# Linear attention on one core: four batches combined two steps earlier, and the later half's row scaling reworked

## The chip, the cores and the metric

The kernel runs on one core of a Trainium2 chip. The metric is the device time of one launch in microseconds; the figure quoted for a kernel is the median of its runs.

## What is computed

The reference is a chain of six sublayers on `x` of 8 batches of 512 tokens, 128 wide: two sparse feed-forward layers (8 experts) around a softmax attention, then two sparse feed-forward layers (16 experts, top 2, capacity) around a linear attention. Each sublayer reads a layer norm of `x` and adds to `x`. The change lies in the linear attention and in what its neighbours hand to it and take from it:

```python
x = x + 0.5 * _L1_ffn_ref(_layernorm(x, axis=-1), ...)   # its combine is carried into the next stage
x = x + _L1_attn_ref(_layernorm(x, axis=-1), L1_attn_Wq, L1_attn_Wk, L1_attn_Wv, L1_attn_Wo)
x = x + 0.5 * _L1_ffn_ref(_layernorm(x, axis=-1), ...)   # its routing is done under the stage

q = _feature_map((x @ Wq.T).reshape(b, n, H, HD))        # elu(a) + 1
k = _feature_map((x @ Wk.T).reshape(b, n, H, HD))
kv = jnp.einsum('bnhd,bnhm->bhdm', k, v)                 # per batch and head
out = numerator / (denominator + EPS)
```

## The kernel before

Tokens lie in 32 tiles of 128, four tiles to a batch (`GT = 4`, `NG = 8` batches). `X` stays in SBUF for the whole program. Each engine runs a program written out by hand, in order, and semaphores join the five programs; there is no scheduler. The stage of interest is `linear`, present in the programs of POOL (L756), ScalarE (L1116), TensorE (L1588) and VectorE (L2224).

The stage runs as a software pipeline of steps `i = 0 … 8`. In step `i`, VectorE does:

- `by_head(i)` (L2250): masks the key-value sums out of PSUM. TensorE's `numerators(i)` (L1627, matmuls of L1633) waits for it.
- For batches four to seven, two steps ahead: `gather` twice (L1719, eight operations of L1725) adds the two gated expert outputs of the preceding feed-forward layer to `X`, and `lin_moments` (L2228) forms mean, minus mean and variance for the layer norm of that batch.
- `divide(i)` (L2256), which waits for `numerators(i)`, then `features(i+1)` (L2236), which waits for ScalarE's exponentials.
- `choose(i-1)` (L2275): the two best experts of batch `i-1` from the router's logits.
- `residual(i)` (L2267): adds the output projection of batch `i` to `X`, then `lin_moments(i)` for the next layer's norm.
- `place(i-1)` (L1787): the slots of batch `i-1` in the experts' buffers, the last operation being the cast of L1800.

A layer norm is finished on two other engines. POOL's `deviation_of` (L759) turns the variance into an inverse deviation in five operations (L762 to L766), and ScalarE centres the rows in one pass (`centre`, L1119, with the operand minus mean) and multiplies them by the inverse deviation in a second (`scale`, L1126). For the batch entering the stage the results go to `XS` (`front_centre`, `front_scale`); for the batch leaving it they go to `XR` (`batch_centre`, `batch_scale`, L1174 to L1178), and TensorE turns those rows (`turn_rows`, L1652) for the router's logits. The first four batches enter with an inverse deviation made by VectorE in the preceding layer (`inverse_deviation`, L1734, twelve operations) and one pass on ScalarE (`front_single`, L906) whose operands are minus mean times inverse deviation as bias and the inverse deviation as scale.

POOL sends the rows of each batch to the experts' buffers: `dispatch(r)` (L768) issues eight indirect DMAs (L704), four in each half, once `place(r)` has given the slots and ScalarE's `second_rows(r)` the copies. In step `i`, POOL's program holds: half of `dispatch(i-2)`, the inverse deviation of the entering batch `i+2`, the other half, the inverse deviation of the leaving batch `i`. The next feed-forward layer loads rows only when all sends have landed (L626).

Expert outputs come back through `YC`, two buffers: `load_outputs` (L464) for batch `b` waits until batch `b-2` has been combined.

Of the kernel before, what the change touches and what calls it, by code (L numbers as in the profile page):

```python
# [15 lines left out]
D = 128  # L16
# [3 lines left out]
GT = SEQ // P  # L20
# [43 lines left out]

XCHUNKS = NG
LRANK = 192
ROUTER = E0 + GT * E0
RING = 4
XRING = 8
# [65 lines left out]
def build(nc, x_in, cst_in, w_in, ex0_in, ex1_in, out):  # L135
# [5 lines left out]
    with ctx:  # L141
# [335 lines left out]
        def batch(n):  # L477
            return 0 <= n < NG
# [214 lines left out]
        def _(pool):  # L693
# [62 lines left out]
            def linear(L):  # L756
                f = ffn_of(L + 1)

                def deviation_of(b, s_in, s_out, n):  # L759
                    a = [LN[:, k, b * GT:b * GT + GT] for k in range(12)]  # L760
                    pool.wait_ge(s_in, n)
                    chain(pool.tensor_tensor(a[9], a[6], a[7], ALU.pow))  # L762
                    chain(pool.tensor_tensor(a[10], a[9], a[9], ALU.mult))
                    chain(pool.tensor_tensor(a[11], a[10], a[6], ALU.mult))
                    chain(pool.tensor_scalar(a[10], a[11], -0.5, 1.5, ALU.mult, ALU.add))
                    pool.tensor_tensor(a[1], a[9], a[10], ALU.mult).then_inc(s_out, 1)  # L766

                def dispatch(r, half):  # L768
                    pool.wait_ge(s_row, NG * f + r + 1)
                    pool.wait_ge(s_slot, NG * f + r + 1)  # L770
                    for j in range(2 * half, 2 * half + 2):
                        t = r * GT + j
                        for k in range(2):
                            send(L + 1, t, k)

                pool.wait_ge(s_cleared2, 16 * E1)
                for i in range(NG + 2):
                    if batch(i - 2):
                        dispatch(i - 2, 0)
                    if batch(i + 2) and i + 2 >= FRONTS:  # L780
                        deviation_of(i + 2, s_l1v, s_l1d, i + 3 - FRONTS)
                    if batch(i - 2):
                        dispatch(i - 2, 1)
                    if batch(i):
                        deviation_of(i, s_l2v, s_l2d, i + 1)

            def attention(L):
# [117 lines left out]
        def _(act):  # L905
# [210 lines left out]
            def linear(L):  # L1116
# [9 lines left out]
                def scale(rows, b, s_mid, s_in, s_out, n):  # L1126
                    act.wait_ge(s_mid, n)
                    act.wait_ge(s_in, n)
                    for j in range(GT):
                        t = b * GT + j  # L1130
                        ins = act.activation(rows[:, j, 0:D], rows[:, j, 0:D], ACT.Identity, scale=RSTD[:, t:t + 1])
                    ins.then_inc(s_out, 1)
# [42 lines left out]
                    centre(XR[:, 0, r * GT:r * GT + GT], r, s_l2v, s_l2m, r + 1)  # L1175

                def batch_scale(r):
                    scale(XR[:, 0, r * GT:r * GT + GT], r, s_l2m, s_l2d, s_l2x, r + 1)  # L1178

                def batch_rows(r):  # L1180
                    act.wait_ge(s_l2t, r + 1)
# [11 lines left out]
                exps(0)  # L1193
                front_rows(1)
                for i in range(NG + 1):
                    if batch(i - 1):
                        batch_centre(i - 1)
                    if batch(i + 1):
                        negative_parts(i + 1)
                    if batch(i - 1):  # L1200
                        batch_scale(i - 1)
                    if batch(i + 1):
                        exps(i + 1)
                    if batch(i - 1):
                        batch_rows(i - 1)
                    if batch(i + 2):
                        front_centre(i + 2)
                    if batch(i):
                        out_rows(i)
                    if batch(i + 2):  # L1210
                        front_scale(i + 2)
                    if batch(i - 1):
                        second_rows(i - 1)
                    if batch(i + 2):
                        front_rows(i + 2)
# [494 lines left out]
        def _(dve):  # L1710
# [513 lines left out]
            def linear(L):  # L2224
# [42 lines left out]
                def residual(b):  # L2267
                    xb = X[:, b * GT:b * GT + GT, :]
                    dve.wait_ge(s_lo2, b + 1)
                    dve.tensor_tensor(xb, bank(7).rearrange("p (a b) -> p a b", a=GT), xb, ALU.add)\  # L2270
                       .then_inc(s_lres, 1)
                    dve.wait_ge(s_lres, b + 1)
                    lin_moments(b, s_l2v)

                def choose(r):  # L2275
                    n = NG * f + r + 1
# [8 lines left out]
                for i in range(NG + 1):  # L2285
                    if batch(i):
                        by_head(i)
                    if batch(i + 2) and i + 2 >= FRONTS:
                        gather(f - 1, i + 2, 0)
                        gather(f - 1, i + 2, 1)  # L2290
                        lin_moments(i + 2, s_l1v)
                    if batch(i):
                        divide(i)
                    if batch(i + 1):
                        features(i + 1)
                    if batch(i - 1):
                        choose(i - 1)
                    if batch(i):
                        residual(i)
                    if batch(i - 1):  # L2300
                        place(i - 1, E, bank(4, LRANK, LRANK + GT * E), NG * f + i)

# [68 lines left out]
```

## Time and profile before

| what | value |
|---|---|
| median of three runs | 1545.36 us (1541.81 to 1554.27) |
| the profiled execution's own time | 1548.12 us |
| its span, first to last instruction | 1546.3 us |
| mean granted TensorE clock | 0.913 of full speed |
| busy over the span: PE, VectorE, ScalarE, POOL | 1207.0, 833.2, 728.9, 727.6 us |

The profiled execution is one run; its own time is 2.8 us above the median, and 1.8 us of it lie outside its span. All times inside the program are counted from the span's start. The stage takes from about 1214 us to 1365 us; it is a tenth of the span, and the page's shares for the whole program say little of it. Steps are counted here from the start of one `by_head` to the next. A granted clock of 1.0 is 2.4 GHz and 0.5 is 1.2 GHz, the two levels.

### The profile page before, as it was taken

How to read it: one execution, taken by the hardware profiler on the slowest of the kernel's cores; microseconds unless marked ns; L12 is line 12 of the kernel's file. 1: busy time of each engine (PE TensorE's matmuls, PEld its weight loads, DVE VectorE, ACT ScalarE, POOL GpSimd, SP SyncE). 2: the span in 40 equal slices, each digit the busy share in tenths (PEclk: the TensorE clock that was granted, in tenths of full speed). 3: DMA queues.
4: the chain of work that ended last, by engine and by line, in shares of the span. 5: the costliest groups of instructions: out<-in, count | busy, mean ns of one | idle time of the engine just before them, and what ended most of it. 6: DMA issues, size and time to landing. Idle time of an engine off the chain costs nothing.

```text
span 1546.3 us, 23348 instructions
## 1 busy us (share of the span) xinstructions
PE 1207.0 (78%) x7329; PEld 799.4 (52%) x7329; DVE 833.2 (54%) x2723; ACT 728.9 (47%) x1494; POOL 727.6 (47%) x968
## 2 busy tenths in 40 slices
PE   3227999789999999999629977716999777559994
PEld 2216988422232322322229966614888656448884
DVE  6541155678898999888222545351214677512124
ACT  3213444267677767677414534322444466324341
POOL 3567445222233435524544465653554257635543
PEclk9999999789999999999859999857999987679997
DMA  9144788744355343241047865333557321135586
GB/s 283 40 147 141 208 248 248 207 133 125 103 147 151 100 134 115 82 140 36 19 143 206 244 192 175 112 116 113 172 174 249 94 77 68 38 107 169 161 248 201
DMA packets 164073, 226.83 MB, mean 147 GB/s; under 512 B 20656, under 2 KB 123440, under 8 KB 163952
## 3 DMA queue, kind: packets, MB, share of 16 engines
q1 hardware_dynamic: 119152, 174.05, 38.6%
q0 software_dynamic: 18304, 37.65, 7.1%
q10 hardware_dynamic: 26496, 13.64, 3.0%
q8 instruction: 60, 0.98, 0.3%
q14 instruction: 61, 0.50, 0.1%
HBM read 152.81 MB, written 72.20 MB: 146 GB/s over the span
## 4 chain that ended last, share of the span: by engine, by line
PE 52%; DVE 15%; issue 13%; DMA 7%; POOL 3%; SPq 3%; another core or an unknown queue 3%; ACT 3%; ACTq 0%; POOLq 0%; DVEq 0%
PE PS L1338 16%; PE PS L1328 15%; PE PS L1437 5%; PE PS L1460 5%; DVE arena L2120 5%; DMA arena<-experts 3%; PE PS L1318 2%; PE PS L1445 2%; PE PS L1423 1%; POOL dispatched L890 1%; ACT arena L1058 1%; DVE BST L1715 1%; DVE X L1725 1%; POOL dispatched L704 1%
## 5 line engine op out<-in xcount | busy, mean ns | idle before, releaser
L730 POOL DMA_INDIRECT expert_out<-arena x316 | 304.5, 964 | 350.6 <-issue 243.0
L964 ACT ACTIVATE arena<-PS,arena 128x256 f32<-128x256 f32 (+1 forms) x568 | 265.8, 498 | 410.3 <-PE PS L1328 346.0
L1058 ACT ACTIVATE arena<-PS 128x512 f32<-128x512 f32 x512 | 286.3, 596 | 127.8 <-PE PS L1437 121.7
L1338 PEld LDWEIGHTS PS<-arena 128*128 128x128 f32 x2528 | 311.9, 196 | 31.6 <-issue 17.8
L1328 PE MATMUL PS<-arena 128*128 128x256 f32 (+1 forms) x1136 | 312.7, 418 | 19.0 <-DMA arena<-experts 11.9
L1338 PE MATMUL PS<-arena 128*128 128x128 f32 x2528 | 315.8, 280 | 14.6 <-DVE arena L1992 7.4
L2120 DVE TENSOR_REDUCE arena<-PS 128x2 f32<-128x1024 f32 x256 | 302.8, 1219 | 23.3 <-PE PS L1447 21.8
L1992 DVE TENSOR_TENSOR arena<-PS,arena 128x256 f32<-128x256 f32 (+1 forms) x142 | 64.6, 455 | 410.1 <-PE PS L1338 313.8
L1328 PEld LDWEIGHTS PS<-arena 128*128 128x128 f32 x1136 | 210.8, 196 | 72.1 <-DMA arena<-experts 13.6
L704 POOL DMA_INDIRECT dispatched<-arena x192 | 185.4, 966 | 104.8 <-issue 59.6
L1437 PE MATMUL PS<-arena 96*128 96x512 bf16 x512 | 172.7, 390 | 12.4 <-ACT arena L1058 6.8
L1460 PE MATMUL PS<-arena 128*9 128x512 f32 x1024 | 134.2, 597 | 2.5 <-ACT arena L1065 1.7
L1437 PEld LDWEIGHTS PS<-arena 96*128 96x128 bf16 x512 | 45.2, 99 | 166.7 <-ACT arena L1058 138.6
L1318 PE MATMUL PS<-CST,arena 128*128 128x128 f32 x316 | 61.1, 285 | 79.6 <-DMA arena<-dispatched 59.7
L890 POOL DMA_INDIRECT dispatched<-arena x64 | 62.6, 978 | 106.7 <-DVE arena L2120 94.8
L1982 DVE COPY arena<-PS 128x256 f32<-128x256 f32 (+1 forms) x142 | 63.6, 448 | 62.1 <-PE PS L1318 54.8
L1445 PE MATMUL PS<-arena 64*128 64x512 bf16 x256 | 84.2, 397 | 12.4 <-DVE arena L2120 7.9
L1447 PE MATMUL PS<-arena 64*128 64x512 bf16 x256 | 84.3, 398 | 0.0
L1318 PEld LDWEIGHTS PS<-CST,arena 128*128 128x128 f32 x316 | 40.0, 147 | 84.6 <-issue 45.4
L1725 DVE SCALAR_TENSOR_TENSOR X<-YC,GATE,X 128x128 f32<-128x128 f32 x256 | 73.7, 351 | 14.0 <-DMA YC<-expert_out 11.4
L920 ACT ACTIVATE arena<-X,LN 128x128 f32<-128x128 f32 x64 | 26.4, 483 | 80.0 <-DVE LN L1746 56.3
L1445 PEld LDWEIGHTS PS<-arena 64*128 64x128 bf16 x256 | 17.7, 94 | 77.1 <-DVE arena L2120 39.6
(258 smaller groups left out, 1231.7 us busy)
## 6 DMA issues: line engine op xcount, KB each, us to landing
arena<-experts SPq DMA_DIRECT2D x142, 578.0 KB
qk_products<-arena SPq DMA_DIRECT2D x48, 384.0 KB
arena<-qk_products SPq DMA_DIRECT2D x64, 288.0 KB
arena<-dispatched SPq DMA_DIRECT2D x110, 129.0 KB
dispatched<-FILL SPq DMA_DIRECT2D x32, 322.5 KB
YC<-expert_out ACTq DMA_DIRECT2D x40, 256.0 KB
arena<-qk_products SPq DMA_DIRECT2D x64, 128.0 KB
arena<-dispatched SPq DMA_DIRECT2D x32, 193.5 KB
```

The costliest lines, as they stand in the source:

```text
L704: pool.indirect_dma_start(buffer_of(L), bass.IndirectOffsetOnAxis(ap=SLOT[:, k, t:t + 1], axis=0), XR[:, k, t, :], None).then_inc(s_first ...
L730: pool.indirect_dma_start(YK, bass.IndirectOffsetOnAxis(ap=ID[:, s:s + 1], axis=0), YS[:, s, :], None).then_inc(s_yo[r], 16)
L964: act.activation(HT[:, tau % PAIR, q, 0:S * P], hidden_chunk(S, q), func, bias=WE[:, r, 2 * DFF + q:2 * DFF + q + 1]).then_inc(s_g, 1)
L1058: act.activation(PT[:, G % 2, j, k, :], bank(4 + k % 2), ACT.Exp, scale=float(1.0 / np.sqrt(HD))).then_inc(s_exp, 1)
L1318: mm = pe.transpose(bank(4, P * s, P * s + P), XP[:, r, s, 0:D], ident)
L1328: pe.matmul(hidden_chunk(size(f, tau), q), WE[:, r, q * P:q * P + P], XPT[:, tau % PAIR, 0:N], start=True, stop=True).then_inc(s_h, 1)
L1338: mm = pe.matmul(bank(6, P * s, P * s + P), HT[:, tau % PAIR, q, P * s:P * s + P], WE[:, r, DFF + q * D:DFF + q * D + D], start=(q == 0), ...
L1437: pe.matmul(bank(4 + k % 2), KS[0:STACK, G % QK_RING, j, P * k:P * k + P], QS[0:STACK, G % QK_RING, j, :], start=True, stop=True).then_inc ...
L1445: pe.matmul(bank(2 * w), QS[0:HALF, r, head, P * a:P * a + P], KS[0:HALF, r, head, :], start=True, stop=True)
L1460: mm = pe.matmul(bank(6)[32 * j:32 * j + HD + 1, :], VA[:, G // 4 % V_RING * GT + k, G % 4 * 4 + j, :], PT[:, G % 2, j, k, :], start=(k == ...
L1725: ins = dve.scalar_tensor_tensor(out=X[:, t, :], in0=YC[:, b % 2, k, j, :], scalar=GATE[:, k, t:t + 1], in1=X[:, t, :], op0=ALU.mult, op1= ...
L2120: dve.tensor_reduce(MX[:, G % 2, head:4:2, a], PS[:, 1024 * w:1024 * w + 1024].rearrange("p (a b) -> p a b", a=2), AX_X, ALU.max).then_inc ...
```

## The change

Three edits, all in the linear stage.

1. VectorE's `gather` and `lin_moments` of batches four to seven stand in steps 0 to 3, four batches ahead, where they stood in steps 2 to 5. POOL's inverse deviation of those batches moves in its program with them. ScalarE's `front_centre` and `front_scale` stay where they were. The loads of batches six and seven into `YC` wait for the combining of batches four and five and may so start earlier.
2. For the leaving batches four to seven (`TURNS = 4` and above), VectorE's `residual` runs `moments` and the twelve operations of `inverse_deviation` in place of `lin_moments`, and signals `s_l2d` itself. POOL's five operations for these batches are gone.
3. For the same batches, ScalarE's `batch_centre` is gone and `batch_scale` is one pass of four operations with both operands, in the place where the second pass stood.

```diff
+TURNS = NG // 2
@@ POOL, linear
-                    if batch(i + 2) and i + 2 >= FRONTS:
-                        deviation_of(i + 2, s_l1v, s_l1d, i + 3 - FRONTS)
+                    if batch(i + FRONTS):
+                        deviation_of(i + FRONTS, s_l1v, s_l1d, i + 1)
...
-                    if batch(i):
+                    if i < TURNS:
                         deviation_of(i, s_l2v, s_l2d, i + 1)
@@ ScalarE, linear
                 def batch_scale(r):
-                    scale(XR[:, 0, r * GT:r * GT + GT], r, s_l2m, s_l2d, s_l2x, r + 1)
+                    if r < TURNS:
+                        scale(XR[:, 0, r * GT:r * GT + GT], r, s_l2m, s_l2d, s_l2x, r + 1)
+                    else:
+                        act.wait_ge(s_l2d, r + 1)
+                        for t in range(r * GT, r * GT + GT):
+                            ins = act.activation(XR[:, 0, t, 0:D], X[:, t, :], ACT.Identity,
+                                                 bias=LN[:, 8, t:t + 1], scale=RSTD[:, t:t + 1])
+                        ins.then_inc(s_l2x, 1)
...
-                    if batch(i - 1):
+                    if 0 <= i - 1 < TURNS:
                         batch_centre(i - 1)
@@ VectorE, linear
-                    lin_moments(b, s_l2v)
+                    if b < TURNS:
+                        lin_moments(b, s_l2v)
+                    else:
+                        moments(b)
+                        inverse_deviation(b, s_l2d)
...
-                    if batch(i + 2) and i + 2 >= FRONTS:
-                        gather(f - 1, i + 2, 0)
-                        gather(f - 1, i + 2, 1)
-                        lin_moments(i + 2, s_l1v)
+                    if batch(i + FRONTS):
+                        gather(f - 1, i + FRONTS, 0)
+                        gather(f - 1, i + FRONTS, 1)
+                        lin_moments(i + FRONTS, s_l1v)
```

Line numbers of the changed kernel are one to eight higher. VectorE, step 6, before: the residual of batch 6, its moments, `place(5)` and `by_head(7)`.

```order
L2270 TENSOR_TENSOR X<-PS,X 128x512
L1715 BN_STATS BST<-X 128x6 x4
L2232 BN_AGGR LN<-BST 128x2 x4
L2233 TENSOR_SCALAR LN<-LN 128x4
L2234 TENSOR_SCALAR LN<-LN 128x4
L1790 TENSOR_TENSOR arena<-PS,CST 128x64
L1797 TENSOR_TENSOR arena<-arena 128x128
L1799 TENSOR_REDUCE arena<-arena 128x2x4
L1800 CAST arena<-arena 128x2x4
L2252 TENSOR_TENSOR arena<-PS,CST 128x128
L2253 TENSOR_SCALAR arena<-CST,PS 128x16
```

After, the same place from the end of the inverse deviation on; ahead of these rows stand the residual (L2278), `moments` and the deviation's first eight operations.

```order
L1749 TENSOR_TENSOR LN<-LN 128x4
L1750 SCALAR_TENSOR_TENSOR LN<-LN 128x4
L1752 SCALAR_TENSOR_TENSOR LN<-LN 128x4
L1754 SCALAR_TENSOR_TENSOR LN<-LN 128x4
L1798 TENSOR_TENSOR arena<-PS,CST 128x64
L1805 TENSOR_TENSOR arena<-arena 128x128
L1807 TENSOR_REDUCE arena<-arena 128x2x4
L1808 CAST arena<-arena 128x2x4
L2260 TENSOR_TENSOR arena<-PS,CST 128x128
L2261 TENSOR_SCALAR arena<-CST,PS 128x16
```

Between the variance and `place(5)` (L1790, now L1798) stood two operations, and twelve stand there now; `place(5)` and `by_head(7)` come behind them. ScalarE, the turn of the steps that handles the leaving batch 5, before: from the entering batch's rows copied (L1149) to the leaving batch's turned rows copied (L1184).

```order
L1149 ACTIVATE XT<-PS 128x512
L1123 ACTIVATE arena<-X,LN 128x128 x4
L1157 ACTIVATE arena<-PS 128x512
L1161 ACTIVATE arena<-PS 128x4x128
L1162 ACTIVATE arena<-PS 128x512
L1131 ACTIVATE arena<-arena,LN 128x128 x4
L1167 ACTIVATE arena<-arena 128x512
L1168 ACTIVATE arena<-arena 128x512
L1184 ACTIVATE XT<-PS 128x512
```

After:

```order
L1150 ACTIVATE XT<-PS 128x512
L1158 ACTIVATE arena<-PS 128x512
L1162 ACTIVATE arena<-PS 128x4x128
L1163 ACTIVATE arena<-PS 128x512
L1184 ACTIVATE arena<-X,LN 128x128 x4
L1168 ACTIVATE arena<-arena 128x512
L1169 ACTIVATE arena<-arena 128x512
L1192 ACTIVATE XT<-PS 128x512
```

The four centring operations (L1123) ahead of the copies for query and key are gone; the four scaling operations between these copies and the exponentials (L1167, now L1168) take `X` and two columns of `LN`. POOL, the end of the stage, before: from the deviation of batch 6 to the last sends.

```order
L766 TENSOR_TENSOR LN<-LN 128x4
L704 DMA dispatched<-arena 69632x129 x8
L762 TENSOR_TENSOR LN<-LN 128x4
L763 TENSOR_TENSOR LN<-LN 128x4
L764 TENSOR_TENSOR LN<-LN 128x4
L765 TENSOR_SCALAR LN<-LN 128x4
L766 TENSOR_TENSOR LN<-LN 128x4
L704 DMA dispatched<-arena 69632x129 x16
```

After, the same place: the last deviation that is left, that of batch 3, and all sends behind it.

```order
L705 DMA dispatched<-arena 69632x129 x4
L763 TENSOR_TENSOR LN<-LN 128x4
L764 TENSOR_TENSOR LN<-LN 128x4
L765 TENSOR_TENSOR LN<-LN 128x4
L766 TENSOR_SCALAR LN<-LN 128x4
L767 TENSOR_TENSOR LN<-LN 128x4
L705 DMA dispatched<-arena 69632x129 x48
L731 DMA expert_out<-arena 10752x128 x80
```

Six blocks of five operations are gone from between the sends, and the last 48 sends (batches two to seven) follow each other, each batch's with its own waits for slots and rows.

## Rows read from the trace of the kernel before

**Rows 1.** One line, L704: count, ns min/median/max, first and last start
```profile
L704 POOL DMA_INDIRECT dispatched<-arena x64: 954/958/1088, 1253.0 to 1362.9; - x64
```

**Rows 2.** The chain that ended last, at the stage end: start us, us
```profile
1365.27 2.72 DMA arena<-dispatched
```

**Rows 3.** Timeline of POOL: start us, us, line, operation, count, idle before
```profile
1266.97 1.22 POOL L762 TENSOR_TENSOR LN<-LN 128x4 f32<-128x4 f32 x1
...
1304.14 0.97 POOL L704 DMA_INDIRECT dispatched<-arena  x1 [0.30 <-issue]
1305.14 1.05 POOL L762 TENSOR_TENSOR LN<-LN 128x4 f32<-128x4 f32 x1
...
1307.82 1.06 POOL L704 DMA_INDIRECT dispatched<-arena  x1 [0.52 <-issue]
...
1343.82 1.07 POOL L704 DMA_INDIRECT dispatched<-arena  x1 [0.52 <-issue]
```

**Rows 4.** Stretches, steps 0, 4, 6: us, five engines busy, clock, DMA, GB/s
```profile
1225.48:1237.18 11.70, 8.70 (x43) 6.51 (x43) 5.20 (x18) 5.56 (x11) 0.00 (x0) 0.85 0.01 2
1280.18:1296.45 16.27, 12.22 (x59) 10.22 (x59) 12.38 (x62) 9.86 (x26) 12.49 (x19) 0.71 0.11 38
1312.89:1328.51 15.62, 9.27 (x55) 7.91 (x53) 8.75 (x44) 7.01 (x18) 10.21 (x14) 0.87 0.12 38
```

**Rows 5.** Timeline of VectorE, steps 0 to 7
```profile
1230.85 0.23 DVE L2260 TENSOR_SCALAR arena<-PS 128x64 f32<-128x64 f32 x1 [4.93 <-PE PS L1633]
...
1240.83 0.22 DVE L2260 TENSOR_SCALAR arena<-PS 128x64 f32<-128x64 f32 x1 [3.22 <-PE PS L1633]
...
1265.51 2.31 DVE L1725 SCALAR_TENSOR_TENSOR X<-YC,GATE,X 128x128 f32<-128x128 f32 x8
...
1269.17 0.17 DVE L2233 TENSOR_SCALAR LN<-LN 128x4 f32<-128x4 f32 x1
1269.25 0.16 DVE L2234 TENSOR_SCALAR LN<-LN 128x4 f32<-128x4 f32 x1
...
1296.65 0.23 DVE L2253 TENSOR_SCALAR arena<-CST,PS 128x16 f32<-128x16 f32 x1
...
1313.09 0.23 DVE L2253 TENSOR_SCALAR arena<-CST,PS 128x16 f32<-128x16 f32 x1
...
1325.33 0.69 DVE L2270 TENSOR_TENSOR X<-PS,X 128x512 f32<-128x512 f32 x1 [2.25 <-remote]
...
1328.71 0.23 DVE L2253 TENSOR_SCALAR arena<-CST,PS 128x16 f32<-128x16 f32 x1
...
1338.78 0.69 DVE L2270 TENSOR_TENSOR X<-PS,X 128x512 f32<-128x512 f32 x1 [0.94 <-PE PS L1648]
...
1341.95 0.17 DVE L1800 CAST arena<-arena 128x8 uint32<-128x8 f32 x1
```

**Rows 6.** Timeline of TensorE, steps 5 to 7
```profile
1301.28 1.14 PE L1633 MATMUL PS<-arena 128*128 128x144 f32 x8
...
1315.15 1.14 PE L1633 MATMUL PS<-arena 128*128 128x144 f32 x8
...
1321.40 2.07 PE L1648 MATMUL PS<-WT,arena 128*128 128x128 f32 x8 [0.69 <-ACT arena L1172]
...
1328.99 2.29 PE L1633 MATMUL PS<-arena 128*128 128x144 f32 x8 [3.93 <-DVE arena L2253]
```

**Rows 7.** Timeline of SyncE: load of batch 5 of the expert outputs
```profile
1216.97 0.91 SPq L471 DMA_DIRECT2D YC<-expert_out  x2
```

**Rows 8.** Timeline of VectorE, before the stage: one inverse deviation, first, last
```profile
1217.74 0.17 DVE L1738 TENSOR_SCALAR LN<-LN 128x4 f32<-128x4 f32 x1
...
1219.92 0.16 DVE L1746 SCALAR_TENSOR_TENSOR LN<-LN 128x4 f32<-128x4 f32 x1
```

**Rows 9.** Timeline of ScalarE: scaling in one pass, then with one operand
```profile
1245.74 1.64 ACT L912 ACTIVATE XS<-X,LN 128x128 f32<-128x128 f32 x4
...
1302.45 1.27 ACT L1131 ACTIVATE arena<-arena,LN 128x128 f32<-128x128 f32 x4
```


## The prediction

> **What bounds the kernel now.** I read the stage from its end. The sends of POOL come first: all 64 indirect DMAs of the stage start between 1253.0 and 1362.9 us and take 0.96 us each [rows 1]. The chain that ended last then shows the next layer's row loads, at 1365.27, which wait for all of them [rows 2]. So the stage ends when POOL has issued its last send, and in a stretch of 110 us POOL seems to be the pace. The reader is to see next what stands between the sends. In POOL's timeline a send starts 1.26 us after another (0.96 and 0.30 of issue); from 1304.14 to 1307.82 one inverse deviation lies between two sends and costs 3.68 - 1.26 = 2.42 us [rows 3].
>
> What feeds POOL comes third. The last 16 sends (batches 6 and 7) start at 1343.82 [rows 3]; the slots of batch 6 are cast at 1341.95 and ready at 1342.12 [rows 5]. POOL is therefore only 1.7 us behind its input there. The slots come out of the steps of the other four engines, and the table by stretch gives the length of these: 11.7 us in step 0, 16.3 in step 4, 15.6 in step 6 [rows 4]. In step 0 VectorE is busy for 5.2 us, in step 4 for 12.4 of 16.3. No engine fills a step; a serial chain through ScalarE, TensorE and VectorE does, and the last thing to ask is where in that chain each edit falls. Numbers below are against the profiled execution (its own time 1548.12, span 1546.3); since that run is 2.76 above the median of the runs shown, the forecast is the median, 1545.36, plus the sum.
>
> **Part 1, batches combined earlier.** One such block on VectorE is eight operations of `gather` in 2.31 us and the moments behind them, 1265.51 to 1269.41, or 3.9 us [rows 5]. Put into step 0 it falls into a wait of 4.93 us for `numerators`, and into step 1 into one of 3.22 us [rows 5]; there it pushes `divide` by 3.9 - 3.2 = 0.7 us, which ends in the wait that `features` has for ScalarE's exponentials. Cost 0 to 0.7, taken as 0. The data are there: batch 5's load was issued at 1216.97, behind batch 4's in the same queue [rows 7], and in step 0 DMA moves 2 GB/s, so nothing is still landing [rows 4]. In steps 2 and 3 one block replaces another. In steps 4 and 5 the block goes, which should be worth 2 x 3.9 us if VectorE were the limit. It is not: `numerators(5)` starts on TensorE at 1301.28 although VectorE's `by_head(5)`, which it needs, had ended at 1296.88 [rows 5, 6], because the entering batch's projections stand ahead of it, and `divide` needs `numerators`. Gain 0 to 3.9, taken as 0, the side of the row. On POOL two of the ten deviations among the sends move ahead of them, and ScalarE's waits for them in `front_scale` go; the rows scaled there are next in line for TensorE only later.
>
> **Part 2, the deviation on VectorE.** Twelve operations of an inverse deviation run from 1217.74 to 1220.08, 2.34 us [rows 8]. They replace two that run from 1269.17 to 1269.41, 0.24 us [rows 5]. So 2.10 us are added behind every residual from batch 4 on, ahead of `place` and of the next `by_head`. Four cases:
> - Step 4: `by_head(5)` ends at 1296.88 and 4.4 us pass before its user starts [rows 5, 6]. Hidden.
> - Step 5: `by_head(6)` ends at 1313.32, `numerators(6)` starts at 1315.15 [rows 5, 6]. Slack 1.83, so 0.27 us get through to `divide`, and again end in `features`' wait for the exponentials. Taken as 0.
> - Step 6: there is no entering batch left, and TensorE waits 3.93 us for `by_head(7)` (1328.71 + 0.23) and starts at 1328.99 [rows 5, 6]. The cover is gone: +2.10 on everything behind, the residual of batch 7 too.
> - Step 7: the slots of batch 6 come after the deviation of batch 7. Before, they were ready at 1342.12, but POOL spent the time to 1343.82 on its own deviation. Now they are ready 2.10 later, 1344.22 by the old clock; with 0.3 us of issue the sends start at 1344.5, against 1343.82: +0.7.
>
> **Part 3, one pass on ScalarE.** The pass with both operands takes 1.64 us for four tiles, the pass with one takes 1.27 [rows 9]. The second pass stands on the chain (between the entering batch's copies and its exponentials, behind which the turned rows wait); the centring pass stood beside TensorE's projections. So the change removes 1.27 us that were hidden and adds 0.37 that are not: +0.37 for batch 4 and +0.37 for batch 5, 0.74 together. For batches 6 and 7 it is covered, by `numerators(7)` ahead of the turn and by the 16 sends still queued (bounds 0 and 0.74, taken as 0).
>
> **Part 4, POOL without deviations.** Six of ten go, 6 x 2.42 = 14.5 us of POOL's time. With the slots of batch 6 at the end of a chain that has become longer, POOL now waits for slots instead: this time turns into idle. The end is the start of the send of batch 6, plus 16 sends, as before.
>
> The Trainium skill would add something here. A send (three statistics over all 64: 954, 958, 1088 ns) shows no trace of what VectorE does beside it [rows 1]; a deviation's first operation took 1.22 us while a `gather` ran and 1.05 us elsewhere [rows 3, 5]. The page "SBUF — State Buffer", section "SBUF: two separate sides", says that VectorE with two operands from SBUF and a GpSimd operation that reads SBUF share a port pair as a lock, the later one standing still until the other is done. By it, taking `gather` from under the sends of steps 4 and 5 would free up to 2 x 2.31 us on POOL; by the rows it frees 2 x 0.17. Either lands in time that POOL now idles, and the sum stays.
>
> **One stall that is chance.** The residual of batch 6 started 2.25 us after VectorE was free, with no engine of the core as releaser [rows 5]; the projection it needs had ended at 1323.47 [rows 6], so 1.8 us of that are unexplained. Neighbouring steps have none. I count it as gone with half a chance: -0.9 (bounds -1.8 and 0).
>
> **Sum.** 0.74 + 2.10 + 0.70 - 0.90 = +2.6 us. That is 1548.12 + 2.6 = 1550.7 for an execution like the profiled one and 1545.36 + 2.6 = 1548.0 for the median. By the bounds: -1.8 - 3.9 + 0.74 + 2.1 + 0.7 = -2.2 at the low end, and 0.74 + 0.74 + 2.8 + 0.7 + 0.3 = +5.3 at the high end.
>
> **Rivals.**
> - *The granted clock decides, and no change or a small gain comes out.* Step 4 had a granted clock of 0.71 and took 16.3 us, step 6 had 0.87 and took 15.6 with 1.8 of stall, that is 13.8 [rows 4]. If the shorter VectorE work lets TensorE run at its upper level (2.4 GHz) through steps 4 and 5, each gives back up to 2.5 us: 3.5 - 5.0 - 1.8 = -3.3, or 1542. For it: the gathers leave just these two steps. Against: TensorE's own chain sets them.
> - *POOL is the pace.* Then the 14.5 us come off whole: 1530.9. For it: 110 us of sends nearly without gaps. Against: a backlog of 1.7 us where it would have to be 14.
> - *VectorE becomes the bound of the later half, and it is slower.* The place is `by_head` of steps 5 and 6: from the point at which it ends later than the entering batch's projections, each step pays the 2.10 in full. The slack to be lost is 4.4 us in step 4 and 1.83 in step 5. If both are lost (a step at the upper clock shortens TensorE's part), add 2 x 2.1; if TensorE, waiting longer, is granted its lower level (1.2 GHz) in steps 6 and 7, add 2 x 2.5: 2.6 + 4.2 + 5.0 = +11.8, or 1557.
> - *The change doesn't do what it says*, the earlier gathers standing still for data: 0.01 by the queue rows; each us of it is a us of step 0 or 1.
>
> **How the numbers follow.** The forecast, +1 to +5, has 0.62; the clock rival 0.20; the slower rival 0.14; POOL as the pace 0.03; missing data 0.01. About 1%, 15.5 us, is what a measurement of this kernel tells from no change; the three runs alone spread by 12.5. Faster by more needs POOL as the pace and a little luck: 0.03. Slower by more needs the slower rival with a further low step: 0.03. Within: 0.94. The range leaves out POOL as the pace and the far end of the slower case, and adds to the bounds what runs scatter: 1539 to 1556.
>
> **What the changed profile would show.** Right: TensorE's wait before `numerators(7)` near 6.0 us in place of 3.9; POOL idle ahead of the sends of batches 3 to 7, most of all before batch 6; the 16 last sends starting some 5.7 us after the residual of batch 7 began, and 20 us from there to the end; step 4 as long as before although VectorE is 4 us less busy in it; the wait of `divide` in step 0 down from 4.93 to about 1. Wrong: the last sends start earlier than 1340; POOL still without gaps in steps 5 to 7; steps 4 and 5 at 14 us or less; a wait for a DMA ahead of a `gather`.

## The result

The changed kernel took 1555.99 us at the median (1550.48 to 1563.52), the kernel before 1547.01 beside it (1541.81 to 1554.27). The ratio is 1.0056 with a 95% interval of 1.0039 to 1.0073: slower by 8.7 us (6.0 to 11.3), under 1%. The forecast was +2.6 us: the sign was right and the size wrong, for the whole interval lies above +5.3, the high end of the sum's bounds. The 1555.99 us still lie inside the stated range of 1539 to 1556, by a hundredth of a us. That is luck: the range reaches so far to leave room for the scatter of runs, and the delays that follow stand nowhere in its working. The profiled execution took 1559.61 us (span 1557.8, mean granted clock 0.907 after 0.913).

First the signs that were announced. Stretches of the changed kernel, steps 0, 4 and 6 by `by_head` (us, the five engines' busy time, clock, DMA):

```profile
core 0: us, PE busy (x) PEld busy (x) DVE busy (x) ACT busy (x) POOL busy (x), PEclk, DMA share, GB/s
1228.64:1240.15 11.51, 8.50 (x43) 6.36 (x43) 8.87 (x36) 5.57 (x11) 1.85 (x5) 0.87 0.16 48
1283.78:1301.68 17.90, 11.69 (x61) 9.46 (x62) 10.48 (x53) 9.65 (x26) 10.99 (x15) 0.86 0.11 37
1321.29:1338.15 16.86, 7.71 (x47) 6.57 (x45) 10.47 (x54) 6.12 (x14) 7.68 (x8) 0.68 0.10 31
```

Step 0 holds 3.7 us more of VectorE than before and is no longer [rows 4], so the early gathers fit into its waits. From the timelines of VectorE, TensorE and ScalarE, steps 0, 5 and 6 (start us, us, idle before and its releaser):

```profile
1233.82 0.23 DVE L2268 TENSOR_SCALAR arena<-PS 128x64 f32<-128x64 f32 x1 [0.92 <-PE PS L1641]
...
1318.05 0.17 DVE L1746 TENSOR_SCALAR LN<-LN 128x4 f32<-128x4 f32 x1
...
1320.23 0.17 DVE L1754 SCALAR_TENSOR_TENSOR LN<-LN 128x4 f32<-128x4 f32 x1
...
1321.78 1.25 PE L1641 MATMUL PS<-arena 128*128 128x144 f32 x8 [0.23 <-DVE arena L2261]
...
1322.56 1.65 ACT L1184 ACTIVATE arena<-X,LN 128x128 f32<-128x128 f32 x4
...
1338.63 2.29 PE L1641 MATMUL PS<-arena 128*128 128x144 f32 x8 [6.63 <-DVE arena L2261]
```

`divide` waits 0.92 us in step 0 (4.93 before, about 1 announced). An inverse deviation runs from 1318.05 to 1320.40, 2.35 us. `numerators(6)` at 1321.78 waits 0.23 us for `by_head`, so the slack of step 5 is just used up, as worked out. `numerators(7)` at 1338.63 waits 6.63 us (3.93 before [rows 6], 6.0 announced). The pass with both operands takes 1.65 us. Step 4 was to be as long as before and took 17.90 us after 16.27; a delay that comes below lies in it. VectorE is 1.9 us less busy in it and not 4, for the deviation of batch 4 now lies there too. The stage's sends:

```profile
L705 POOL DMA_INDIRECT dispatched<-arena x64: 957/961/1207, 1256.1 to 1373.4; - x64
```

The second timeline has what was not announced. It shows POOL's last send of a batch and the first of the next, and three handoffs of TensorE to ScalarE and VectorE:

```profile
1296.37 0.72 PE L1606 MATMUL PS<-CST,XS 128*128 128x128 f32 x4
...
1297.12 0.96 POOL L705 DMA_INDIRECT dispatched<-arena  x1 [0.30 <-issue]
...
1299.64 0.60 ACT L1150 ACTIVATE XT<-PS 128x512 f32<-128x512 f32 x1 [5.17 <-remote]
...
1302.55 0.96 POOL L705 DMA_INDIRECT dispatched<-arena  x1 [4.47 <-DVE arena L1808]
...
1309.81 0.73 PE L1650 MATMUL PS<-CST,arena 128*128 128x128 f32 x4
...
1311.42 0.96 POOL L705 DMA_INDIRECT dispatched<-arena  x1 [0.30 <-issue]
...
1313.17 0.60 ACT L1173 ACTIVATE arena<-PS 128x512 f32<-128x512 f32 x1 [3.15 <-remote]
...
1322.16 0.96 POOL L705 DMA_INDIRECT dispatched<-arena  x1 [9.78 <-DVE arena L1808]
...
1328.01 2.08 PE L1656 MATMUL PS<-WT,arena 128*128 128x128 f32 x8 [0.69 <-ACT arena L1173]
...
1331.01 0.96 POOL L705 DMA_INDIRECT dispatched<-arena  x1 [0.30 <-issue]
...
1332.87 0.69 DVE L2278 TENSOR_TENSOR X<-PS,X 128x512 f32<-128x512 f32 x1 [3.18 <-remote]
...
1339.02 0.96 POOL L705 DMA_INDIRECT dispatched<-arena  x1 [7.05 <-DVE arena L1808]
...
1354.40 0.96 POOL L705 DMA_INDIRECT dispatched<-arena  x1 [5.57 <-DVE arena L1808]
```

POOL is idle ahead of the sends of batches 3 to 6, 4.47 to 9.78 us each, as forecast, though the longest is ahead of batch 4 and not of batch 6, and ahead of batch 7 there is none. The last 16 sends start 6.24 us behind the residual of batch 7 (5.7 announced) and take 20.0 us from 1354.40 to the end. But look at the three rows released by `remote`: no instruction of the core ended just before them that could have released them. Below, such a handoff is called held: the work waited for has ended, and the engine that waits starts long after. TensorE had turned the rows of batch 6 at 1296.37 + 0.72 = 1297.09, and ScalarE read them at 1299.64, 2.55 us later. The second handoff came 1313.17 - 1310.54 = 2.63 late, the third (residual of batch 6) 1332.87 - 1330.09 = 2.78 late. That is 7.96 us, where the kernel before had 1.86 us once [rows 5, 6]. Each of the three resumes 0.8 to 1.6 us after POOL ended the last of eight sends in a row (1298.08, 1312.38, 1331.97).

Residual to residual, the stage adds up like this (us from VectorE's timeline, granted clock in brackets; the last two kernels are experiments below, the last column runs from residual 7 to the end of the last send):

| | 0-1 | 1-2 | 2-3 | 3-4 | 4-5 | 5-6 | 6-7 | 7-end |
|---|---|---|---|---|---|---|---|---|
| before | 13.01 (0.92) | 14.00 (0.87) | 15.01 (0.84) | 16.21 (0.71) | 16.50 (0.71) | 15.62 (0.85) | 13.45 (0.60) | 25.05 |
| after | 13.11 (0.91) | 13.86 (0.87) | 15.69 (0.83) | 14.14 (0.86) | 21.25 (0.74) | 16.87 (0.80) | 15.29 (0.50) | 26.19 |
| long break | 12.84 (0.94) | 14.09 (0.86) | 14.50 (0.85) | 16.46 (0.71) | 14.77 (0.85) | 16.58 (0.71) | 15.30 (0.50) | 26.04 |
| middle break | 13.10 (0.91) | 13.78 (0.87) | 15.75 (0.83) | 14.69 (0.85) | 14.21 (0.86) | 16.86 (0.70) | 15.29 (0.61) | 26.09 |

Counted with the way to residual 0, which is 0.19 us shorter, the stage from the first `by_head` to the last send's end is 7.36 us longer: 7.96 - 1.86 = 6.10 of held handoffs, 1.84 in step 6-7, 1.14 behind residual 7, 2.07 less in step 3-4 at the higher granted clock, and 0.35 in all the rest. The other 4.1 us of the difference between the two profiled executions lie outside the stage (3.16 ahead of it); two executions of the changed kernel began the stage 9.6 us apart (1228.64 and 1238.23).

### The profile page after: what moved, and what is told of

Its sections match the earlier page's. It is cut to its first block, busy times and chain, and to the rows that moved or that the text cites. A ratio compares the mean times of both kernels' runs of the same rounds, so it can differ in the third digit from the quotient of the medians.

```text
span 1557.8 us, 23348 instructions
## 1 busy us (share of the span) xinstructions
PE 1210.9 (78%) x7329; PEld 796.2 (51%) x7329; DVE 840.4 (54%) x2763; ACT 727.2 (47%) x1478; POOL 721.9 (46%) x948
## 4 chain that ended last, share of the span: by engine, by line
PE 51%; DVE 17%; issue 9%; DMA 8%; POOL 5%; ACT 4%; SPq 3%; another core or an unknown queue 2%; POOLq 0%; ACTq 0%; DVEq 0%
PE PS L1336 15%; PE PS L1346 14%; PE PS L1445 6%; PE PS L1468 5%; DVE arena L2128 5%; DMA arena<-experts 3%; POOL dispatched L705 3%; PE PS L1453 2%; PE PS L1326 2%; PE PS L1431 1%; POOL dispatched L891 1%; DVE BST L1723 1%; DVE X L1733 1%; ACT arena L1059 1%
## 5 line engine op out<-in xcount | busy, mean ns | idle before, releaser
L1336 PE MATMUL PS<-arena 128*128 128x256 f32 (+1 forms) x1136 | 316.4, 421 | 21.0 <-DMA arena<-experts 11.8
L1346 PE MATMUL PS<-arena 128*128 128x128 f32 x2528 | 310.7, 277 | 4.5 <-DVE arena L2000 2.8
```

The source lines that it names most:

```text
L1336: pe.matmul(hidden_chunk(size(f, tau), q), WE[:, r, q * P:q * P + P], XPT[:, tau % PAIR, 0:N], start=True, stop=True).then_inc(s_h, 1)
L1346: mm = pe.matmul(bank(6, P * s, P * s + P), HT[:, tau % PAIR, q, P * s:P * s + P], WE[:, r, DFF + q * D:DFF + q * D + D], start=(q == 0), ...
```

## The experiments

Theories, from the first to the last: **places** (an edit costs what it adds on the chain, the forecast); **early block** (the earlier gathers carry the rest); **stalls by order** (the held handoffs belong to this order of work); and, once four traces lay side by side, **run of sends** (they come behind eight sends without a break) against **idle POOL** (they come when POOL has run dry). Times are compared within one group of runs: beside the second and third group the kernel before took 1560.27 and 1557.58 us.

**Experiment 1, the early gathers alone.**

```diff
-TURNS = NG // 2
+TURNS = NG
```

> The earlier combining alone: batches 4 to 7 are gathered and combined in steps 0 to 3, and all eight inverse deviations of the residuals stay on GpSimd, with two passes on ScalarE. Theory of places (what is added counts only where it stands on the chain): 0 us, at most +0.7 from step 1, and VectorE's wait for the numerators in step 0 near 1 us instead of 4.93. Theory of the early block (it is the earlier gathers, by what they pull forward or by three steps that now run with less spare time, that carry the unforecast part of the loss): +4 to +6 us. A gain of 2 us or more would mean that steps 4 and 5 were bound by VectorE after all.

Measured 1.0024 (1.0004 to 1.0044), +3.7 us. Two of the held handoffs are there, both at VectorE's residual:

```profile
1298.08 0.96 POOL L705 DMA_INDIRECT dispatched<-arena  x1 [0.30 <-issue]
...
1300.57 0.69 DVE L2278 TENSOR_TENSOR X<-PS,X 128x512 f32<-128x512 f32 x1 [3.80 <-remote]
...
1314.57 0.96 POOL L705 DMA_INDIRECT dispatched<-arena  x1 [0.30 <-issue]
...
1317.11 0.69 DVE L2278 TENSOR_TENSOR X<-PS,X 128x512 f32<-128x512 f32 x1 [3.43 <-remote]
```

They resume 1.53 and 1.58 us after sends 24 and 32 end (1299.04, 1315.53). Two more stand behind sends 40 and 48, at VectorE's slots of batches 5 and 6, with 1.34 and 0.69 us of idle time. So the held handoffs come without the deviations on VectorE and without the one pass. What the edit changes on POOL is the order: without the deviations of batches 6 and 7 among them, the sends of batches 2 and 3 have become runs of eight. The time doesn't give their price, though: in this one profile the stage is only 0.8 us longer than before (139.15 after 138.35), since step 3-4 takes 3.5 us more and step 5-6, where the kernel before had its held residual, 2.8 less.

**Experiment 2, deviations and one pass alone.** The gathers, and POOL's deviations for them, at `i + 2` as before:

```diff
-                    if batch(i + FRONTS):
-                        gather(f - 1, i + FRONTS, 0)
+                    if batch(i + 2) and i + 2 >= FRONTS:
+                        gather(f - 1, i + 2, 0)
...
```

> The deviations on VectorE and the one pass on ScalarE for batches 4 to 7, with the gathers where they were before (steps 2 to 5). Theory of places: +3.5 us (0.74 for the one pass of batches 4 and 5, 2.10 for the deviation of batch 6, 0.70 for that of batch 7). Theory of stalls (the three waits of 3 to 5 us that no engine of the core releases come with this order of the work): +8 to +9 us as in the whole change, with such waits in steps 4 to 6 again. Theory of the early block: +2.6 to +4.7, the rest of +8.7 being in the gathers.

Measured 1.0024 (0.9998 to 1.0050), +3.7 us: the theory of places by its number, but not by its trace.

```profile
1323.89 0.96 POOL L705 DMA_INDIRECT dispatched<-arena  x1 [0.30 <-issue]
...
1326.47 0.69 DVE L2278 TENSOR_TENSOR X<-PS,X 128x512 f32<-128x512 f32 x1 [2.99 <-remote]
...
1341.50 0.95 POOL L705 DMA_INDIRECT dispatched<-arena  x1 [0.30 <-issue]
...
1342.55 0.69 DVE L2278 TENSOR_TENSOR X<-PS,X 128x512 f32<-128x512 f32 x1 [2.55 <-remote]
```

Behind sends 24 and 32, which here have a deviation between their halves, nothing is held. Behind 40 and 48 the residuals of batches 6 and 7 come 1.62 and 0.10 us after POOL's run ends, with no releaser. Batches 4 and 5 go out as runs of eight in the kernel before too; only its residual of batch 7 (1338.78 [rows 5]) was through before the second run ended at 1340.29. The new runs of eight, batches 2 and 3, come from the early gathers alone.

**Experiments 3 and 4, the deviations of two batches only.** `TURNS = 6` for batches 6 and 7; for batches 4 and 5:

```diff
-                    if i < TURNS:
-                        deviation_of(i, s_l2v, s_l2d, i + 1)
+                    if i in TWICE:
+                        deviation_of(i, s_l2v, s_l2d, TWICE.index(i) + 1)
...
```

with `TWICE = [0, 1, 2, 3, 6, 7]` wherever `TURNS` stood.

> The whole change with the deviations of batches 6 and 7 alone on VectorE (batches 4 and 5 stay on GpSimd with two passes). Theory of places: +2.8 us, TensorE's wait before the numerators of batch 7 near 6.0 us. Theory that the slack of steps 4 and 5 is lost (the deviations of batches 4 and 5 reach the chain): at least 4 us less than the whole change, so +4.5 or under, and the same figure as the first theory, so the next kernel has to tell them apart. Theory of stalls: +6 to +9.

> The whole change with the deviations of batches 4 and 5 alone on VectorE (batches 6 and 7 stay on GpSimd with two passes). Theory of places: +0.74 us, for the one pass with two operands instead of one on the chain. Theory that the slack of steps 4 and 5 is lost: +4.2 to +5.5 us, with the numerators of batches 5 and 6 started by VectorE. Theory of stalls: +5 or more, with waits that no engine of the core releases in steps 4 and 5, while the end of the stage shows no delay of its own.

Measured 1.0067 (1.0043 to 1.0090), +10.4 us, and 1.0036 (1.0016 to 1.0055), +5.6 us. The intervals of the parts and the whole overlap, so the times alone settle nothing. The traces do: ScalarE's turned rows of batch 6 are held in both, with the same 5.18 us of idle time, behind send 24, and in experiment 3, POOL goes straight into a deviation there (0.03 us later). Idle POOL is not the condition. Experiment 4 has a second one behind send 32; in experiment 3 the handoffs there are at most 1.23 us late. The stage of experiment 3 is 4.4 us longer than before (142.77), so more than half of the +10.4 lies outside the stage and is not explained here. Step 6-7 took 15.35 us with batch 6 on VectorE and 13.47 with batch 6 on POOL: the forecast 2.10 measured as 1.9. TensorE's wait before `numerators(7)` was 4.93 us in experiment 3, not 6.0.

**Experiment 5, the whole change a second time.**

> The whole change, unedited, a second time. If the waits of TensorE's users that no engine of the core releases are tied to POOL's sends, they stand at the same places in this execution: ScalarE's turned rows of batch 6 in step 4, its output rows in step 5, VectorE's residual of batch 6, each resumed 0.8 to 1.6 us after the end of the 24th, 32nd and 40th send of the stage. If they are chance, they stand elsewhere or are gone, and the time comes out near +3.5. Time by the first: +6 to +11 us, as before.

Measured 1.0075 (1.0045 to 1.0104), +11.7 us.

```profile
1306.58 0.96 POOL L705 DMA_INDIRECT dispatched<-arena  x1 [0.30 <-issue]
...
1309.24 0.60 ACT L1150 ACTIVATE XT<-PS 128x512 f32<-128x512 f32 x1 [5.34 <-remote]
...
1341.61 0.96 POOL L705 DMA_INDIRECT dispatched<-arena  x1 [0.30 <-issue]
...
1344.29 0.69 DVE L2278 TENSOR_TENSOR X<-PS,X 128x512 f32<-128x512 f32 x1 [3.11 <-remote]
```

The same two places again (sends end at 1307.54 and 1342.57, resumed 1.70 and 1.72 later); ScalarE's output rows of step 5 were late too, 1.59 us behind send 32. A fourth is new: VectorE's residual of batch 7 was held until 1359.80, while the last send of batch 5 was still being issued. Places that come back, at the same instructions and behind the same sends, are not chance; which handoffs are hit does vary a little.

**Experiments 6 and 7, a break in the run.** Scratch work (`breathe()`) between the halves of batches 2 to 5, five operations on a tile that nobody reads or one fill:

```diff
+                    if 2 <= i - 2 < 6:
+                        breathe()
                     if batch(i - 2):
                         dispatch(i - 2, 1)
```

> The whole change, and POOL gets five operations on a scratch tile (about 2.4 us, which nobody waits for) between the first four and the last four sends of batches 2 to 5. In the traces so far the unreleased waits stand only behind eight sends in a row, and none behind four sends with a deviation on either side (the kernel before in steps 4 and 5). Theory of the run of sends: the waits behind sends 24, 32 and 40 are gone although POOL does 10 us more work; 4 to 6 us faster than the whole change, so +2.5 to +4.5 against the kernel before. Theory of idle POOL (the waits come when POOL runs out of work): the same waits stay, since POOL still runs dry behind the eighth send; +7 to +9. Theory of places without stalls: no change, +8.7.

> As the kernel with the 2.4 us of scratch work, but with a single small fill of 128 x 4 values in its place (some 0.2 us, a gap of 0.5 to 1 us between the two sends). Tells whether any break in the row of sends does, or a long one. If any break: the waits are gone as there, +2.5 to +4.5. If the break must be long enough for something to drain: the waits stay, +7 to +9.

The long break gave 1.0007 (0.9989 to 1.0025), +1.1 us, 10.6 less than the whole change beside it, although POOL has more to do. No handoff of the stage carries the label `remote`. ScalarE reads the turned rows of batch 6 0.04 us after they are ready:

```profile
1304.43 0.63 PE L1617 MATMUL PS<-CST,XS 128*128 128x128 f32 x4
...
1305.10 0.60 ACT L1161 ACTIVATE XT<-PS 128x512 f32<-128x512 f32 x1 [2.63 <-issue]
```

The latest handoff is 0.6 us late, that of ScalarE's output rows in step 5. This is the test that decides: the other engines' code is unchanged. The fill gave 1.0034 (1.0007 to 1.0061), +5.3 us. That interval, +1.1 to +9.5, holds both forecasts, so the trace has to tell, and in it two held ones remain, behind sends 24 and 48, and one that is 1.1 us late behind send 40:

```profile
1297.36 0.96 POOL L706 DMA_INDIRECT dispatched<-arena  x1 [0.30 <-issue]
...
1298.31 0.12 POOL L779 MEMSET SCR<- 128x4 f32 x1
...
1298.71 0.97 POOL L706 DMA_INDIRECT dispatched<-arena  x1 [0.28 <-POOL SCR L779]
...
1302.52 0.96 POOL L706 DMA_INDIRECT dispatched<-arena  x1 [0.30 <-issue]
...
1305.13 0.60 ACT L1156 ACTIVATE XT<-PS 128x512 f32<-128x512 f32 x1 [5.38 <-remote]
```

The gap between sends 4 and 5 is here 1298.71 - 1298.32 = 0.39 us, of which 0.12 is the fill; the run goes on as if it were whole, and ScalarE resumes 1.65 us behind its end. Behind send 32 nothing is held in this trace.

**Experiment 8, the middle break.** `breathe()` with the first of the five operations alone, a power.

> The whole change with one scratch operation of about 1.05 us (the power) on POOL between the halves of batches 2 to 5, between the break that did nothing (0.2 us) and the one that removed the waits (five operations, 2.4 us). If the break has to cover what a send leaves behind (the waits resumed 1.5 to 1.7 us after a run's end), 1.05 us and the two gaps of issue are about enough and the waits behind sends 24, 32 and 40 go: +1 to +4 against the kernel before. If not, they stay: +5 to +9.

Measured 1.0011 (0.9983 to 1.0039), +1.7 us.

```profile
1293.76 0.96 POOL L707 DMA_INDIRECT dispatched<-arena  x1 [0.30 <-issue]
...
1294.73 1.06 POOL L780 TENSOR_TENSOR SCR<-SCR 128x4 f32<-128x4 f32 x1
...
1296.08 1.04 POOL L707 DMA_INDIRECT dispatched<-arena  x1 [0.29 <-POOL SCR L780]
...
1298.11 0.63 PE L1613 MATMUL PS<-CST,XS 128*128 128x128 f32 x4
...
1298.78 0.60 ACT L1157 ACTIVATE XT<-PS 128x512 f32<-128x512 f32 x1 [2.63 <-issue]
```

With a gap of 1296.08 - 1294.72 = 1.36 us nothing is held in the stage: TensorE's turned rows end at 1298.74 and ScalarE reads them at 1298.78, where the whole change lost 2.55 us. So in this stage 0.39 us are too little and 1.36 were enough.

**Experiment 9, `by_head` ahead of the deviation.**

```diff
                         moments(b)
+                        if batch(b + 1):
+                            dve.wait_ge(s_rank, NG * f + b)
+                            by_head(b + 1)
                         inverse_deviation(b, s_l2d)
...
```

(Left out here: TensorE's router logits of batches 4 to 7 wait for the slots of the batch before, which lie in the same bank, and the steps call `by_head` up to batch 4 alone.)

> The whole change, with by_head of the next batch ahead of the deviation in the residuals of batches 4 to 6 (behind the moments, and behind the ranks that share its bank). Theory of places: in step 6 the numerators of batch 7 start some 2.5 us after the residual of batch 6 began, in place of 6.2, and VectorE's divide, now limited by the deviation and the slots ahead of it, 2 us earlier; the end 2 us earlier than the whole change, +6.5. Steps 4 and 5 the same. If the deviation of batch 6 was not on the chain, no difference in the time from the residual of batch 6 to that of batch 7 (15.3 us in the changed kernel's profile).

Measured 1.0041 (1.0023 to 1.0059), +6.4 us.

```profile
1343.12 0.69 DVE L2278 TENSOR_TENSOR X<-PS,X 128x512 f32<-128x512 f32 x1 [1.39 <-PE PS L1656]
...
1345.67 2.29 PE L1641 MATMUL PS<-arena 128*128 128x144 f32 x8 [1.20 <-DVE arena L2261]
```

`numerators(7)` starts 2.55 us behind the residual, in place of 1338.63 - 1332.87 = 5.76 (the rows don't give the 6.2 of the expectation), and step 6-7 takes 13.98 us in place of 15.29 and 15.51: 1.3 to 1.5 of the 2 us come back, so the deviation was on the chain. Experiment 12, below, has the same order with the long break, and its step takes 14.09 us in place of 15.30. The rest of the gain in time can't be read from this trace, whose stage is as long as that of experiment 5 (147.8 and 147.7 us): its step 0-1 took 15.63 us at a clock of 0.72, where others have 13.1 at 0.90.

**Experiments 10 to 12, versions that might beat the kernel before.** The kernel before with the long break in batch 4 alone; that with `by_head(7)` ahead of the slots of batch 5; and the whole change with the long break and the order of experiment 9.

```diff
+                    if i - 2 == 4:
+                        breathe()
...
+                    if i == NG - 2:
+                        dve.wait_ge(s_rank, NG * f + i)
+                        by_head(i + 1)
...
```

> The kernel before, with the five scratch operations on POOL between the first four and the last four sends of batch 4, the one run of eight sends behind which its profile shows an unreleased wait (residual of batch 6, some 1.8 us late). Theory of the run of sends: that wait is gone and the residual of batch 6 comes 1.5 to 2 us earlier; time -1 to -2 us, and the break itself costs nothing, since POOL waits 2.4 us for VectorE behind these sends. Theory that the wait has another cause: it stays, 0 to +2.4.

> The kernel before with the break in the sends of batch 4 and with by_head of batch 7 ahead of the slots of batch 5 in step 6. A try at a version faster than both: -1.8 for the wait and -0.9 for the numerators of batch 7, which start some 2.8 us behind the residual of batch 6 in place of 3.7. -2.5 us if both hold; -0.9 if only the order does; 0 or more if the last sends are held by POOL's own deviations of batches 6 and 7 and not by their input.

> The whole change with the long break (five scratch operations) in the sends of batches 2 to 5 and by_head of the next batch ahead of the deviation in the residuals of batches 4 to 6. If the two corrections add up (10 us and 1.3 us against the whole change), it comes out at -1 to +1 against the kernel before: what the change adds on the chain is then 0.74 for the one pass, 0.70 at the end, and the 2 us of the deviation have been bought back. If moving by_head only shifts the wait, +1 to +4.

Measured 0.9993 (0.9963 to 1.0022), 1.0019 (0.9993 to 1.0046) and 0.9996 (0.9973 to 1.0019). None is faster than the kernel before by what was measured. In experiment 10 (the first of the three) the held residual of batch 6 is gone (step 5-6 took 14.00 us, after 15.62), but step 6-7 took 16.73: the break had pushed POOL's deviation of batch 6, and ScalarE waited for it.

```profile
1340.11 1.28 ACT L1142 ACTIVATE arena<-arena,LN 128x128 f32<-128x128 f32 x4 [4.26 <-POOL LN L768]
```

That the break would cost nothing there was wrong; the second has the same 16.72 us, so its earlier `by_head` had nothing to gain. The third shows that the change need cost nothing: with both corrections it stands at -0.6 us (-4.2 to +3.0).

## Why the prediction held in sign and missed in size

- **Part 1, the early gathers in steps 0 to 3, 0 us.** Right for VectorE (0.92 us of wait left) and for the data. It failed in its last clause: that two of POOL's ten deviations "move ahead of" the sends was noted and costed at nothing. All four entering deviations move up by two batches, so that those of batches 6 and 7, which stood between the fourth and fifth send of batches 2 and 3, now stand in batches 0 and 1. Batches 2 and 3 go out as runs of eight, and behind each a handoff is held, 2.55 and 2.63 us. Experiment 1 has this alone and measures +3.7 (0.6 to 6.8).
- **Part 1, steps 4 and 5 no shorter.** Step 3-4 fell to 14.14 us at 0.86, 2.07 less. That is the clock rival's sum, but the gathers don't own it: in the table, the steps from 1-2 to 5-6 without a held handoff come at 13.8 to 15.8 us with a clock of 0.83 to 0.87 or at 16.2 to 16.9 with 0.70 or 0.71, and where the low ones fall changes from kernel to kernel. The long break, with the gathers early, has 16.46 at 0.71 in that step.
- **Part 2, +2.10 in step 6.** Measured 1.84 (15.29 after 13.45), 1.85 and 1.84 with the breaks, 1.9 between experiments 3 and 4. Right place, a little large.
- **Step 7, +0.70.** Residual 7 to the end: 26.04 to 26.19 where the deviation of batch 7 is on VectorE, 25.05 before. Right place, a little small, 1.0 to 1.1.
- **Part 3, +0.74.** The duration is right (1.65); its part of steps 4 and 5 is below what the clock moves there, and stays open.
- **Part 4, six deviations turn into idle.** Right in that POOL waits ahead of the sends of batches 3 to 6. Four of them, those of the residuals, stood between one batch's sends and the next, and their going makes no new run of eight; the other two are those of part 1.
- **"One stall that is chance", -0.90.** This is the step that failed with the last clause of part 1. The 1.8 us were the same thing, in the one batch whose run of eight ended while a handoff was in flight: POOL's eighth send of batch 4 ran to 1325.27, and the residual of batch 6 started at 1325.33. The change takes nothing from that run, and its two new runs of eight gave such a delay two more places.

```profile
1324.32 0.95 POOL L704 DMA_INDIRECT dispatched<-arena  x1 [0.30 <-issue]
```

A term of this kind was in the working, with the wrong sign: -0.90 where 7.96 - 1.86 = +6.10 was measured. Put in, the sum is 0.74 + 2.10 + 0.70 + 6.10 = 9.6, against 8.7 and 11.7 in the two measurements; without any held handoff, the middle and the long break come out at +1.7 (-2.6 to +6.1) and +1.1 (-1.7 to +3.9), which fits the other three terms, 3.54 together, without telling them one by one.

The slower rival had the time (1557) by the wrong mechanism: no chain of `by_head` in step 5 (0.23 us of wait), and no loss by a lower clock that only the change has: step 6-7 takes 15.29 us at 0.50 and at 0.61 alike.

The prediction weighed the Trainium skill's page "SBUF — State Buffer" (section "SBUF: two separate sides"), by which VectorE and GpSimd can hold each other at a shared port pair. That lock can't be the whole of what was found: the same section keeps ScalarE's ports out of it, and here two of the three held rows are ScalarE's, reading PSUM, 2.55 and 2.63 us late. Nor do the sends get shorter when gathers go from beside them: in the changed kernel they take 957, 961 and 1207 ns (least, median, most), after 954, 958 and 1088.

What stays open is the mechanism: why handoffs are held near the end of a run, most of them until 0.8 to 1.75 us behind it and some only until about its end (0.05 us behind it in the kernel before, 0.10 in experiment 2), and whether it is the number of sends or the missing gap that counts. Behind four sends the stage has smaller delays too, 0.6 us in experiment 6 and 1.1 in experiment 12. Runs of six or seven sends were not tried in this stage.

## What the runs showed of the hardware

A wait that ends with no releaser in the core is not noise here. In the whole trace of the kernel before there are 33 of them over 0.3 us on the compute engines, in that of the changed kernel 35. With a run defined as sends less than 1 us apart, every one of these 68 ends between the fourth send of a run of five or more and 2 us behind its last; from first send to 2 us behind the last, such runs fill 24 and 25% of the two spans. The 142 and 139 runs of four or fewer have none. Over all fourteen traces it is 432 of 475. In each of the 475 the signal came at least 1.5 us after the work that gives it had ended, TensorE's work in 390 and VectorE's own in 85; shorter delays stand in the profile under their releaser's name and are not counted. The experts' stages show it plainest. TensorE, VectorE and POOL of the kernel before, near 980 us:

```profile
975.89 0.96 POOL L730 DMA_INDIRECT expert_out<-arena  x1 [2.82 <-issue]
...
979.47 2.03 PE L1338 MATMUL PS<-arena 128*128 128x128 f32 x16
...
984.85 0.95 POOL L704 DMA_INDIRECT dispatched<-arena  x1 [0.30 <-issue]
...
987.37 0.42 DVE L1992 TENSOR_TENSOR arena<-PS,arena 128x256 f32<-128x256 f32 x1 [4.57 <-remote]
...
988.55 0.95 POOL L730 DMA_INDIRECT expert_out<-arena  x1 [2.75 <-issue]
```

Eight sends run from 975.89 to 985.80. The TensorE work that VectorE waits for ended at 981.50, and VectorE does nothing from 982.80 to 987.37, 1.57 us behind the last send. POOL, which waits for it, starts the next eight 1.18 later. Whether breaks would pay there was not tried.

The other 43 of the 475 keep it from being a rule: 22 end 2.0 to 3.8 us behind a run of five or more, and 21 in or behind runs of two to four. One of these is in the trace of experiment 8 itself, in an experts' stage:

```profile
931.23 0.96 POOL L733 DMA_INDIRECT expert_out<-arena  x1 [1.37 <-issue]
...
936.99 0.42 DVE L2007 TENSOR_TENSOR arena<-PS,arena 128x256 f32<-128x256 f32 x1 [3.19 <-remote]
```

Four sends run from 931.23 to 935.97, behind four others and a gap of 1.37 us, and VectorE is held until 1.02 us behind them. A gap that was enough in the linear stage isn't enough everywhere.

## What to carry to other kernels

Work on an engine that issues DMAs may also be the spacing of its DMAs: before you cost its move at nothing, write down the runs of issues before and after. When a trace has an unexplained stall, look at what the other queues did at that moment and at its twins elsewhere in the trace before calling it chance. And test such a cause with work that nobody waits for: five small scratch operations on POOL in each of four batches took the change from +11.7 to +1.1 us, measured side by side.
